# One kernel, two layers of a state-space scan and then an MLP: the preparation of the MLP's weights moved into the scan's last item

## What was changed

- `prepare_mlp` is gone. `load_mlp` and `load_factors` issue its loads during the last two items, into places of scan tiles that are no longer used, and the loads of the MLP's first three items with them. The loads of the biases stand at the start of the kernel, and `split_bias` there splits them.
- In the last item TensorE spreads scales and multiplies factors for the six weights (`spread_factors`), VectorE merges (`merge`, two operations where there were two and one shared conversion) and takes the low part (`keep_rest`), and ScalarE rounds (`round_mlp`).
- The last two items, whose state nobody reads, leave out the state's update: `new_state`, `turn_b`, `keep_b`, `to_end`, `decay_state`, `add_state`.
- In the last item the squares are summed after the first half of `result`, and `add_squares(n, 1)` comes after the last gate.
- The first item's five convolution tiles have a PSUM bank each, where two banks took turns; its decay sums are split after the second tile and its operands made after the fourth.
- In the MLP the residual input is added for an item three steps ahead, where it was seven.

```diff
+def stays(n):
+
+    return not isinstance(n, int) or n < LAYERS * ITEMS - GROUPS
...
+        def conv_bank(n, i):
+
+            if isinstance(n, int) and n == 0:
+                return (front[1][:, :], mix[0], mix[1], dbank[:, 0, :], dbank[:, 1, :])[i]
+            return front[(i + 1) % 2][:, :]
...
+        def spread_banks(j):
+            return [dbank[:, i, :] for i in range(2)] if j % 2 else [bank[:, :] for bank in front]
...
+            def load_mlp():
+                sp.wait_ge(lo_ready, KD * LAYERS)
+                sp.wait_ge(bias_summed, LAYERS)
+                sp.dma_start(mlp_q[:, :, :, :], w["qweights"].rearrange("j (k p) o -> p j k o", p=P)).then_inc(q_in, 16)
+                sp.wait_ge(u_turned, KD * (LAST + 1))
+                sp.wait_ge(stored, 16 * (ITEMS + 1))
+                for to, of in zip(homes["first"], (dst[1], src[0])):
+                    sp.dma_start(to[:, :, :], item_tokens(of, 0, 0)).then_inc(first_in, 16)
+                for name in ("gamma", "beta"):
+                    sp.dma_start(homes[name][:, :, :], w[name].rearrange("m p k -> p m k")).then_inc(first_in, 16)
+                for m in range(BLOCKS):
+                    sp.dma_start(homes["bias"][:, m, :], w["bias_columns"][2 * m + 1]).then_inc(first_in, 16)
+
+            def load_factors():
+                sp.wait_ge(proj, N_PROJ * (LAST + 1))
+                sp.dma_start(spread[:, :], w["spread"]).then_inc(factors_in, 16)
+                for i in range(2):
+                    sp.dma_start(scales[i][:, :, :], w["scales"][BLOCKS * i:BLOCKS * i + BLOCKS].rearrange("j g o -> g j o")).then_inc(factors_in, 16)
+                sp.dma_start(la[:, :, :], w["lora_a"].rearrange("j r d -> r j d")).then_inc(factors_in, 16)
+                sp.dma_start(lb[:, :, :], w["lora_b"].rearrange("j r o -> r j o")).then_inc(factors_in, 16)
+                sp.wait_ge(stored, 16 * (ITEMS + 3))
+                sp.wait_ge(y_skip, T * LAST)
+                sp.wait_ge(halo_kept, LAST + 1)
+                sp.wait_ge(taps, 3 * QCONV * (LAST + 1))
+                for t in (1, 2):
+                    for i, of in enumerate((dst[1], src[0])):
+                        sp.dma_start(homes["later"][2 * (t - 1) + i][:, :, :], item_tokens(of, t // GROUPS, t % GROUPS)).then_inc(first_in, 16)
...
+            rows = w["biases"].rearrange("(m e) o -> e m o", e=2)[0].partition_broadcast(PARTS * 32)
+            sp.dma_start(homes["brow"][:, :, :], rows).then_inc(brow_in, 16)
+            sp.dma_start(homes["rowself"][:, :], w["rowsel"]).then_inc(brow_in, 16)
...
-                elif i == 1:
-                    pe.wait_ge(dt_biased, n + 1)
-                else:
-                    pe.wait_ge(taps, 3 * QCONV * n + 3 * (i - 1))
-                project(front[(i + 1) % 2], T + QORDER[i])
+                elif not isinstance(n, int) or n > 0:
+                    if i == 1:
+                        pe.wait_ge(dt_biased, n + 1)
+                    else:
+                        pe.wait_ge(taps, 3 * QCONV * n + 3 * (i - 1))
+                project(conv_bank(n, i), T + QORDER[i])
...
             def new_state(n, s):
+                if not stays(n):
+                    return
...
+            def spread_factors(n, j):
+
+                if not isinstance(n, int) or n != LAST:
+                    return
+                if j == 0:
+                    pe.wait_ge(factors_in, 16 * 5)
+                    pe.wait_ge(z_done, T * (LAST + 1))
+                    pe.wait_ge(taps, 3 * QCONV * (LAST + 1))
+                    pe.wait_ge(dops, 2 * (LAST + 1))
+                elif j == 1:
+                    pe.wait_ge(m_done, 4 * (LAST + 1))
+                wait(pe, merged_done, j - 1)
+                scale, rank = spread_banks(j)
+                for kd in range(KD):
+                    nc.tensor.matmul(scale[:, kd * DM:(kd + 1) * DM], spread[:, kd * P:(kd + 1) * P], scales[j // BLOCKS][:, j % BLOCKS, :],
+                                     start=True, stop=True)
+                    last = nc.tensor.matmul(rank[:, kd * DM:(kd + 1) * DM], la[:, j, kd * P:(kd + 1) * P], lb[:, j, :], start=True, stop=True)
+                last.then_inc(factored, 1)
...
                 outputs(n, p, 0)
+                spread_factors(n, 1)
+                spread_factors(n, 2)
                 if more:
                     project_conv(n + 1, 4)
                 new_state(n, 0)
@@ -602,6 +743,9 @@
                 if more:
                     sum_da(n + 1)
                 outputs(n, p, 1)
+                spread_factors(n, 3)
+                spread_factors(n, 4)
+                spread_factors(n, 5)
...
-                square_sums(n)
+                if more:
+                    square_sums(n)
...
                 result(n, layer, 0)
+                if not more:
+                    square_sums(n)
...
+            def round_mlp(n, j):
+                if not isinstance(n, int) or n != LAST:
+                    return
+                act.wait_ge(merged_done, j + 1)
+                nc.scalar.activation(mlp_hi[:, j, :, :], merged[j % 3][:, :, :], ACT.Copy).then_inc(mlp_hi_done, 1)
...
-                add_squares(n, 1)
+                if more:
+                    add_squares(n, 1)
                 gate(n, 3)
+                if not more:
+                    add_squares(n, 1)
                 add_squares(n, 2)
...
+            def split_bias():
+
+                dve.wait_ge(brow_in, 32)
+                left, bias3 = homes["brow"], homes["bias3"]
+                nc.vector.tensor_copy(homes["rowsel"][:, :], homes["rowself"][:, :])
+                for i in range(PARTS):
+                    nc.vector.tensor_copy(part[i][:, :, :], left[:, :, :]).then_inc(parted, 1)
+                    dve.wait_ge(parted, 2 * i + 1)
+                    nc.vector.tensor_copy(bias3[32 * i:32 * i + 32, :, :], part[i][32 * i:32 * i + 32, :, :])
+                    if i < PARTS - 1:
+                        nc.vector.tensor_tensor(rest[i][:, :, :], left[:, :, :], part[i][:, :, :], ALU.subtract).then_inc(parted, 1)
+                        dve.wait_ge(parted, 2 * i + 2)
+                        left = rest[i]
+
+            def merge(n, j):
+                if not isinstance(n, int) or n != LAST:
+                    return
+                if j == 0:
+                    dve.wait_ge(q_in, 16)
+                    dve.wait_ge(proj, N_PROJ * (LAST + 1))
+                dve.wait_ge(factored, j + 1)
+                wait(dve, mlp_lo_done, j - 2)
+                scale, rank = (bank.rearrange("p (k o) -> p k o", k=KD) for bank in spread_banks(j))
+                to = merged[j % 3][:, :, :]
+                nc.vector.scalar_tensor_tensor(to, mlp_q[:, j, :, :], 7.5, scale,
+                                               ALU.subtract, ALU.mult).then_inc(scaled_done, 1)
+                dve.wait_ge(scaled_done, j + 1)
+                nc.vector.scalar_tensor_tensor(to, to, 1.0 / 7.5, rank,
+                                               ALU.mult, ALU.add).then_inc(merged_done, 1)
+
+            def keep_rest(n, j):
+                if not isinstance(n, int) or n != LAST:
+                    return
+                dve.wait_ge(mlp_hi_done, j + 1)
+                dve.wait_ge(merged_done, j + 1)
+                nc.vector.tensor_tensor(mlp_lo[:, j, :, :], merged[j % 3][:, :, :], mlp_hi[:, j, :, :].bitcast(F32), ALU.subtract).then_inc(mlp_lo_done, 1)
...
+                    if i == 1:
+                        split_sums(n)
                     if i == 3:
-                        split_sums(n)
-                    if i == 4:
...
                 scale_c(n, 1)
+                merge(n, 0)
...
                 skip(n, layer, p, 1)
+                merge(n, 1)
+                keep_rest(n, 0)
+                merge(n, 2)
...
                 add_state(n, p, 1)
+                merge(n, 3)
+                keep_rest(n, 1)
+                merge(n, 4)
+                keep_rest(n, 2)
+                merge(n, 5)
+                keep_rest(n, 3)
...
                 mean_square(n)
+                keep_rest(n, 4)
...
                 finish(n, layer, c, p, 0)
+                keep_rest(n, 5)
...
             dve.wait_ge(aexp_ready, 1)
+            split_bias()
...
+        ident, power = homes["kept"][:, C_IDENT:C_IDENT + P], homes["power"]
+        whi, wlo = homes["whi"], homes["wlo"]
+        rowsel, bias3, bias, gamma, beta = (homes[n] for n in ("rowsel", "bias3", "bias", "gamma", "beta"))
+        given = homes["first"] + homes["later"]
+        hin = [[given[2 * u] if p == 0 and u < 3 else sb(f"hin{u}_{p}", [P, NB, DM]) for p in range(2)] for u in range(UNITS)]
+        xin = [given[2 * u + 1] if u < 3 else sb(f"xin{u}", [P, NB, DM]) for u in range(UNITS)]
...
-        prepare_mlp(nc, w, locals())
...
+            for t in range(3, UNITS):
+                load(sp, t)
...
-                add_x(entering(n, 7, 3))
+                add_x(entering(n, 3, 3))
```

(78 more changed lines are left out.)

130 lines of the change are left out of this document (26 added, 104 removed).

## The computation

```python
h = LN(x)
for i in range(2):                       # Mamba-2: 8 heads, head size 64, state size 64
    z, xBC, dt = split((LN(h) * ln_w[i] + ln_b[i]) @ in_proj[i].T)
    dt = softplus(dt + dt_bias[i])
    xh, B, C = split(silu(conv4(xBC) + conv_b[i]))     # causal, 4 taps, 640 channels
    # per head and token: state = exp(dt * -exp(A_log)) * state + dt * x (outer) B;  y = state @ C
    y = scan(xh, B, C, dt) + D[i] * xh
    y = y * silu(z)
    h = h + (y * rsqrt(mean(y * y) + eps) * rms_w[i]) @ out_proj[i].T
x = x + h

h = LN(x)
for m in range(3):                       # MLP: six linear layers, 256 x 256 each
    W = lambda j: (q[j] / 7.5 - 1) * repeat(scale[j], 16) + lora_b[j] @ lora_a[j]
    y = gelu(LN(h @ W(2*m).T + bias[2*m]) * gamma[m] + beta[m])
    h = h + y @ W(2*m + 1).T + bias[2*m + 1]
out = x + h
```

## Baseline

| | |
|---|---|
| Median of 3 runs | 1819.86 us |
| Profiled execution, its own time | 1820.12 us |
| Span in the profile | 1818.3 us |
| Mean granted TensorE clock | 0.969 |
| TensorE matmuls, busy | 1649.7 us (91%) |
| VectorE, busy | 1373.1 us (76%) |
| ScalarE, busy | 1268.5 us (70%) |
| GpSimd, busy | 1194.0 us (66%) |

### Profiler output for the unedited kernel

The page is one execution under the profiler, slowest core; times in us unless marked ns, Lnnn a source line. Parts: engine busy times, 40 slices in busy tenths (PEclk is TensorE's granted clock), DMA queues, the critical chain, the costliest instruction groups (busy, mean ns, idle before and its releaser), DMA issues. The chain is left out here.

```text
span 1818.3 us, 35449 instructions
## 1 busy us (share of the span) xinstructions
PE 1649.7 (91%) x12480; PEld 1300.5 (72%) x12480; DVE 1373.1 (76%) x2947; ACT 1268.5 (70%) x2001; POOL 1194.0 (66%) x1032
## 2 busy tenths in 40 slices
PE   5799999999999998999999999999975699999998
PEld 4477777777777776776777777677754588888887
DVE  4688778888877867788887788888734696878765
ACT  3677777777777766777777777777630577777785
POOL 2377776776777765566566655666640597979785
PEclk9899999999999989999999999999985899999999
DMA  4011111111111111112111111210105203021101
GB/s 151 18 42 48 42 41 40 61 55 40 40 46 40 40 41 42 42 53 65 41 40 46 40 40 50 65 41 29 35 13 161 93 1 118 22 82 59 36 13 47
DMA packets 87269, 91.84 MB, mean 51 GB/s; under 512 B 4928, under 2 KB 82448, under 8 KB 87184
## 3 DMA queue, kind: packets, MB, share of 16 engines
q1 hardware_dynamic: 79360, 79.36, 13.3%
q10 hardware_dynamic: 7824, 11.37, 2.6%
HBM read 57.16 MB, written 25.17 MB: 45 GB/s over the span
## 5 line engine op out<-in xcount | busy, mean ns | idle before, releaser
L864 POOL TENSOR_TENSOR L_xc<-L_xpad,L_vec 128x512 f32<-128x512 f32 x160 | 166.1, 1038 | 315.1 <-ACT L_xpad L667 254.8
L391 PE MATMUL L_front<-L_uhi,L_whi 128*128 128x512 f32 x576 | 248.4, 431 | 11.7 <-DVE L_xc L1097 10.9
L547 PE MATMUL L_mix<-L_wo,L_yg 128*128 128x256 f32 x1024 | 237.9, 386 | 0.0
L391 PE MATMUL L_front<-L_uhi,L_wlo 128*128 128x512 f32 x576 | 230.8, 401 | 0.0
L391 PE MATMUL L_front<-L_ulo,L_whi 128*128 128x512 f32 x576 | 230.6, 400 | 0.0
L706 ACT ACTIVATE L_dbank<-L_dbank 128x1024 f32<-128x1024 f32 x128 | 129.2, 1009 | 140.7 <-PE L_dbank L448 139.9
L1110 DVE TENSOR_TENSOR L_m<-L_dbank,L_gm 128x1024 f32<-128x1024 f32 x128 | 156.0, 1219 | 84.0 <-ACT L_dbank L708 84.0
L547 PEld LDWEIGHTS L_mix<-L_wo,L_yg 128*128 128x128 f32 x1024 | 195.0, 193 | 27.2 <-issue 0.2
L873 POOL TENSOR_TENSOR L_wx<-L_dtx,L_decay 128x512 f32<-128x512 f32 x128 | 132.1, 1043 | 102.6 <-DVE L_dtx L1115 102.6
L856 POOL TENSOR_TENSOR L_yg<-L_yg,L_sz 128x512 f32<-128x512 f32 x128 | 177.4, 1396 | 18.3 <-DVE L_yg L1126 18.3
L667 ACT ACTIVATE L_xpad<-L_front,L_pbias 128x512 f32<-128x512 f32 x160 | 109.2, 683 | 74.8 <-PE L_front L391 74.2
(11 more groups left out here) (169 smaller groups left out, 4385.3 us busy)
## 6 DMA issues: line engine op xcount, KB each, us to landing
h<-L_hres SPq DMA_DIRECT2D x32, 512.0 KB, 3.0
L_hin<-in_x SPq DMA_DIRECT2D x16, 512.0 KB, 4.6
L_hres<-in_x SPq DMA_DIRECT2D x16, 512.0 KB, 3.8
L_cc<-L_xc ACTq DMA_DIRECT2D x64, 128.0 KB, 2.3
L_hin<-h SPq DMA_DIRECT2D x16, 512.0 KB, 4.7
L_hres<-h SPq DMA_DIRECT2D x16, 512.0 KB, 3.7
M_hin<-h SPq DMA_DIRECT2D x16, 512.0 KB, 5.1
M_xin<-in_x SPq DMA_DIRECT2D x16, 512.0 KB, 6.0
```

Source lines behind the costliest of these rows:

```text
L391: last = nc.tensor.matmul(to[:, :], ww[:, kd, tile * P:(tile + 1) * P], a[:, kd, :], start=i == 0, stop=i == len(passes) - 1)
L547: last = nc.tensor.matmul(mix[1 - s][:, (b % 2) * DM:(b % 2 + 1) * DM], yg[:, t, b * P:(b + 1) * P], wo[layer][:, t, :], start=t == 0, sto ...
L864: nc.gpsimd.tensor_tensor(xc[p][:, q, :].rearrange("p (b i) -> p b i", b=NB), xpad[:, q, :, 0:P], vector(layer, "conv_w", q * TAPS, 1).uns ...
```

## A guess before measuring

It took a serial handover, with no MLP work while its weights are prepared, as the bound. Terms 37.8 + 3.4 + 1.5 + 2 + 5 - 2 = 47.7, rounded to 47 us, gave 1773 us, 8 in 10 between 1763 and 1784.

## Measured

The kernel now needs 2.2% less time.

The kernel after takes 1779.76 us (median of 4, 1776.49 to 1782.19) against 1820.52 us for the kernel before in the same comparison (median of 4): a ratio of 0.9775, 95% interval 0.9762 to 0.9789, or 41 us less. The prediction said 1773 us.

The account below looks back on a forecast made before the run.

Parts of the forecast that it names:

- the block: Between scan and MLP: the weights' preparation lies wholly on the path, so removing it gains 37.8 us.
- the additions in front of the statistics: MLP's opening: four additions take 4.63 us; moving three behind the first item's statistics gains about 3.4 us.
- The first item: Kernel's start: bank waits go and VectorE waits less for scores; 6 us gained, less 1 us at the start.
- the bias split: Kernel's start: splitting the biases and loading them there costs 1 us.
- run without gaps: First item: TensorE runs its projections with no waits once the convolution's bank waits, 2.62 us and more, go.
- VectorE's wait for the scores: First item: the 7.53 us VectorE waited there shrinks; no separate size given.
- The last item: Scan's end: idle TensorE and VectorE take the merging work, so 0 to 3 us are gained.
- The six sets of factor matmuls: Last item, TensorE: four matmuls each, two pairs at about 1.05 us each, 10 to 12 us in all.
- at about the same time: Last item: the result's projection, at 1358.79 us before, starts no later or earlier despite the factor sets ahead.
- The item before the last: Item 30: leaving out the state's update frees 1.95 us of TensorE, gaining some 2 us.
- The cold start of the MLP: MLP's start: a colder TensorE clock costs some 2 us.
- The way to a slower kernel: Last item's merges bare (12.4 and 12 us), transfers 10 us late, start and clock 5 us each: 1824 us; slower, chance 0.015.

## Afterwards

### Why the prediction was right in its size, and which terms missed

**The main cause.** The kernel became 41 us faster (1820.5 to 1779.8 us, ratio 0.9775) because the MLP's weights are no longer prepared in a block of their own between the scan and the MLP. From the scan's last store to the MLP's first statistics there were 46.78 us, and there are 6.82 us: 39.96 us gone. With this part of the change alone the kernel took 1789.4 us, 32 us less than before, and its trace has the same 6.81 us there. The prediction put this at 37.8 us for the block and 3.4 us for the additions in front of the statistics, 41.2 us, and that step held. Two additions stand in front of the statistics now and not one, which is the 1.2 us that is missing.

**The first item: right in size, not in how.** Five banks and earlier decay operands were to give 6 us, less 1 us for the bias split. With this part alone the kernel took 1816.4 us against 1821.3 us, 5 us less. The bias split moved VectorE's work on the projection's weights back by 1.5 us, but TensorE was busy with other matmuls until then and came to its first projection only 0.2 us later (24.13 us against 23.92 us). VectorE's first operation on the low parts, before and after:

```profile
17.88 1.41 DVE L974 SCALAR_TENSOR_TENSOR L_wlo<-L_raw,L_vec,L_whi 128x1152 fp32r<-128x1152 f32 x1
```

```profile
19.38 1.41 DVE L1142 SCALAR_TENSOR_TENSOR L_wlo<-L_raw,L_vec,L_whi 128x1152 fp32r<-128x1152 f32 x1
```

And TensorE did not run without gaps, as the prediction had it. Before the change it waited, from its projections' start at 29 us to the scores, 4.46, 1.70 and 1.00 us for the convolution to free a bank and 3.75 us ahead of the matmuls that turn the decay sums, 10.9 us in all. With this part alone the bank waits are gone, the wait ahead of the decay sums is 4.16 us, and two new ones have come, 1.86 us for VectorE's decay operands and 1.98 us for ScalarE to empty a bank of z: 8.0 us in all. The masked scores came 3.9 us earlier by it (58.94 to 55.00 us). VectorE's wait for the scores, which was to shrink from 7.53 us, is 6.17 us after, and 7.6 to 8.7 us in five other traces with the same banks.

**The last item: wrong.** It was to gain 0 to 3 us, on the ground that the item has idle TensorE and VectorE. It lost 6.7 us (47.06 to 53.76 us from the masked scores to the store). The six sets of factor matmuls were sized at 10 to 12 us, and took 14.0 us. That they came so near was luck: the prediction counted "two pairs at about 1.05 us each" for a set, taking a row with x2 for two matmuls. Such a row is one float32 matmul of the kernel's source, so a set has four rows. At the half clock, where they start 0.85 us apart, the 24 rows would be 20.4 us; 17 of them ran at the full clock, 0.43 us apart. The main error was in the idle time that should hold them. In the kernel before, TensorE's largest wait in that item is 7.25 us, ahead of the squares' sum (from 1349.8 us on):

```profile
1357.06 1.87 PE L536 MATMUL L_ybank<-L_ones,L_sq 128*128 128x1 f32 x8 [7.25 <-POOL L_sq L841]
```

The last gate, which the result needs, ended at 1354.39 us, and the change moves the sum behind the result's first half; so some 4.6 us of that wait were left to be filled, in an item that was also to hold 14 us more, and with no merging at all the waits there were 0.84 and 3.41 us. After the change TensorE has no idle time from 1336.9 us to the end of the result at 1370.1 us, so each of the five sets that stand there lengthens the item. The result was to start "at about the same time"; counted from the masked scores it starts 41.9 us into the item and not 37.4 us. Without any merging the item takes 40.95 us and the kernel 1768.1 us: the merging costs 12 us of time for 14 us of TensorE's work, and is all but bare.

**And the clock there was not counted.** The prediction's sum has a cold clock at the MLP's start alone, and not in the last item. There the granted clock fell to 0.50 at about 1344.5 us and again at about 1354.5 us, both times in the middle of factor matmuls with 16 and 32 rows and with TensorE busy all along, and the two stretches reached into the outputs (3.68 us at half clock, 1.97 us at full) and into the result's first half (6.56 us, and 3.70 us for its second). With the same number of factor matmuls at 128 rows, of other data, the clock stayed at 1.00 from 1340 us to the end of the result, the item took 45.2 us and the kernel 1772.7 us; with those data at 32 rows it took 1780.4 us, as the kernel after. By the medians about 7 of the 12 us that the merging costs are this clock, by the ratios about 6; the 95% intervals of the two timings, 0.9714 to 0.9768 and 0.9756 to 0.9791 of the kernel before, still overlap a little, so the size is less sure than the traces' picture, which has the fall in all three traces with the real factors and not in the one at 128 rows. The Trainium skill, "TensorE: Matmul & The Clock Gate", section "Part 1: The HAM clock gate", says that the gate's ratio is set by how busy the engine has been recently. By that the clock would have stayed up here, and the last item would have taken about the 45.2 us that it took at 128 rows. It fell where the profile's busy time was 5.00 of 5.00 us, so the measurement decides: busy time in the profile did not keep the clock up.

**The item before the last: wrong.** Leaving out its state's update was to give 2 us. Item 30 took 39.95 us before, from masked scores to masked scores, and 39.76 us after. TensorE's busy time in it fell from 37.76 to 35.47 us, and its waits grew by 2.1 us: it caught up with VectorE's convolution tiles, the last operation of which starts 31.80 us behind the item's mark in both kernels. These two waits are new in the kernel after:

```profile
1305.41 0.60 PE L518 MATMUL L_front<-L_da,M_kept 128*128 128x32 f32 x4 [0.73 <-DVE L_xc L1302]
...
1310.11 0.29 PE L526 MATMUL L_front<-L_identb,L_cum 128*128 128x128 bf16 x2 [0.94 <-DVE L_xc L1302]
```

With the update put back into both items they are gone, TensorE is busy for 37.76 us again, and the item takes 39.95 us; the kernel took 1780.8 us, within 2 us of the kernel after, and the intervals overlap.

**The cold start of the MLP: not there.** 2 us were set aside for it. From its first statistics to the end the kernel took 403.03 us before and 401.94 us after. The clock was at 0.50 at that start in both: before, it had not risen during the whole preparation.

**The sum.** The forecast was 47.7 us; the two profiled spans differ by 38.5 us. The misses were 8.2 us on the last item, 1.8 us on the one before it and 1.2 us on the handover, against 3.1 us too little for the MLP and 0.9 us for the first item. The other 2.0 us stand between the first item and item 30, where one trace differs from another by more than that (1259.5 to 1265.6 us in eight traces, item 30 included). By the medians the gain is 41 us: hence 1779.8 us where 1773 us was forecast, inside the range of 1763 to 1784 us. The way to a slower kernel, with merging that lies bare (its terms add up to 1823 us and not to the 1824 us that were given), did happen in part, as 12 us, but there were 40 us to pay it from, and the transfers were not late: the factor matmuls began at 1326.27 us right behind the result before them, with no wait.

### What to carry to other kernels

The preparation block between the two pipelines cost its whole length; moved into the last item of the first pipeline it cost its work on the engine that bounds that item, here 12 us in place of 40 us. Count an idle stretch once: where a change both removes the wait and puts work in its place, only one of the two is gained. Work left out of TensorE in item 30 only made it wait for VectorE's convolution, so look for the wait that ends last in each item before crediting it. And count a profile row's matmuls in the kernel's source: here two records are one float32 matmul.

### What the runs showed of the hardware

The granted clock fell, or stayed low, under matmuls with few rows although TensorE was busy without a break. The kernel before shows it too, in its windows view of all engines (the stretch and its length; then the busy time and, in brackets, the instructions of TensorE, its weight loads, VectorE, ScalarE and GpSimd; then the granted clock, the DMA share and GB/s):

```profile
1390.00:1400.00 10.00, 8.94 (x22) 6.46 (x21) 7.00 (x12) 1.89 (x3) 0.00 (x0) 0.50 0.48 170
1400.00:1410.00 10.00, 7.36 (x18) 5.15 (x16) 6.43 (x10) 1.89 (x3) 0.00 (x0) 0.50 0.00 0
```

There TensorE is 89% and 74% busy with matmuls of 16 and 32 rows, and from 1395 to 1405 us it is busy for 10.00 of 10.00 us; the clock stays at 1.2 GHz throughout. The cost is larger than the thin matmuls' own: the full-height ones that follow start cold too (16 records of the result in 6.56 us, where the next 16 took 3.70 us).

Thin factor matmuls are not the only place where it falls. Without any merging, the first 16 records of item 30's result, at full height, took 5.39 us with a granted clock of 0.56 from 1317.5 to 1320 us. Ahead of them stood matmuls of 64 rows, a wait of 0.51 us and the squares' sum, which has one column.

The clock also makes the time of one kernel fall into groups. With the factor matmuls fed 32 rows of other data, five executions lay at 1774 us (two) and at 1780 to 1783 us (three), with mean clocks of 0.981 and of 0.976 to 0.977; the kernel after's own four lie between 1776.5 us (0.982) and 1782.2 us (0.978). That the same kernel measures different numbers of cold matmuls from run to run is stated by the Trainium skill, "TensorE: Matmul & The Clock Gate", section "Part 1: The HAM clock gate"; these executions agree so far as their mean clocks differ. What sets which group an execution falls into stays open.
